# The first chunk of two closing graph layers: four target tiles over each four source tiles, in place of one target tile after another

### What does this kernel compute?

```python
x = _layernorm(x + _L0_gnn_ref(x, ..., src, dst, edge_type_8))       # attention
x = _layernorm(x + _L1_gnn_ref(x, src, dst, L1_gnn_W, L1_gnn_b))     # layer 0 of graph_layers
x = _layernorm(x + _L2_gnn_ref(x, edge_index, L2_gnn_weight, L2_gnn_bias))   # layer 1
x = _layernorm(x + _L3_gnn_ref(x, src, dst, 3125, 3125))             # layer 2

# the core of each plain layer
msgs = jnp.take(h, src, axis=0)
agg = jax.ops.segment_sum(msgs, dst, num_segments=n)
return agg * norm_in[:, None] + b
```

### What was edited?

`products` no longer waits for parts. In layers 0 and 2 the first chunk goes through a new function, `first_products`, which takes a chunk of source tiles as soon as its parts are there and runs all four target tiles over it. The number of products is the same.

```diff
                 for i in range(NT):
-                    if q.c == 0 and k == 0 and i % 4 == 0:
-                        pe.wait_ge(parts_ready, q.layer * QUADS + i // 4 + 1)
                     mm = pe.matmul(acc[q.no % 2][:, k].rearrange("p b d -> p (b d)"), matrix[:, j * P:(j + 1) * P, i],
                                    parts[q.layer % 2][:, i].rearrange("p b d -> p (b d)"), start=(i == 0), stop=(i == NT - 1))
                 if k == q.count - 1:
                     mm.then_inc(acc_ready, 1)
+
+            def first_products(q):
+                if q.no >= 2:
+                    pe.wait_ge(merged, q.no - 1)
+                for c in range(QUADS):
+                    pe.wait_ge(parts_ready, q.layer * QUADS + c + 1)
+                    for k in range(q.count):
+                        for i in range(4 * c, min(4 * c + 4, NT)):
+                            mm = pe.matmul(acc[q.no % 2][:, k].rearrange("p b d -> p (b d)"), matrix[:, k * P:(k + 1) * P, i],
+                                           parts[q.layer % 2][:, i].rearrange("p b d -> p (b d)"), start=(k == 0 and i == 0),
+                                           stop=(i == NT - 1), skip_group_check=True)
+                mm.then_inc(acc_ready, 1)
...
             for c in range(QUADS):
                 q = Chunk(0, c)
+                if c == 0:
+                    first_products(q)
+                    continue
                 if q.last:
                     turn_sums(Chunk(0, c - 1))
                 products(q, 0)
-                if c and not q.last:
+                if not q.last:
                     turn_sums(Chunk(0, c - 1))
                 if q.count > 1:
                     products(q, 1)
-                if c:
-                    times_w(Chunk(0, c - 1), w1)
+                times_w(Chunk(0, c - 1), w1)
...
             for c in range(QUADS):
                 q = Chunk(2, c)
+                if c == 0:
+                    first_products(q)
+                    continue
                 for k in range(q.count):
                     products(q, k)
```

### What does the profiler show before the change?

How to read it: one execution, slowest core, us unless ns; L and a number is a source line. 1 busy time by engine, 2 the same in 40 slices (tenths; PEclk the granted TensorE clock), 3 DMA queues, 4 the chain that set the end, 5 groups by cost and what they waited for, 6 DMA issues and landing times. The chain is left out here.

```text
span 1807.2 us, 33910 instructions
## 1 busy us (share of the span) xinstructions
PE 1328.3 (73%) x9910; PEld 1076.4 (60%) x9917; DVE 1486.8 (82%) x3361; ACT 858.2 (47%) x1704; POOL 1027.6 (57%) x1124
## 2 busy tenths in 40 slices
PE   2354526787887787887877777777777777688987
PEld 1122215666666666666666666666666664278977
DVE  6467755799999999999899999999999978845555
ACT  3765643454445545544455554445555443213540
POOL 1164347777777777777777777777777730000000
PEclk9687865699989999999899999999999978989989
DMA  4265566655566566565656566666666642900000
GB/s 106 13 238 209 240 264 172 176 172 172 173 176 173 176 174 177 172 175 169 175 165 176 173 177 174 176 177 173 181 180 175 176 97 96 371 1 2 2 2 19
DMA packets 95725, 279.91 MB, mean 155 GB/s; under 512 B 33626, under 2 KB 37695, under 8 KB 90870
## 3 DMA queue, kind: packets, MB, share of 16 engines
q0 software_dynamic: 56640, 165.84, 34.3%
q1 hardware_dynamic: 34786, 110.86, 16.2%
q10 hardware_dynamic: 4128, 1.05, 0.4%
HBM read 192.96 MB, written 84.71 MB: 154 GB/s over the span
## 5 line engine op out<-in xcount | busy, mean ns | idle before, releaser
L863 POOL DMA_INDIRECT att_ring<-message_table,l_msg_col x864 | 931.8, 1078 | 277.5 <-issue 260.3
L896 PE MATMUL att_part<-att_val,att_oh 128*128 128x265 f32 x1728 | 500.4, 438 | 184.6 <-ACT att_oh L1008 145.6
L896 PEld LDWEIGHTS att_part<-att_val,att_oh 128*128 128x128 f32 x1728 | 345.8, 210 | 278.8 <-ACT att_oh L1008 197.9
L961 ACT CAST att_windows<-att_cnt 128x500 f32 x405 | 232.5, 574 | 581.7 <-PE att_cnt L916 571.0
L886 PE MATMUL att_xd<-l_node,att_ohT 128*128 x1728 | 249.0, 289 | 32.3 <-issue 26.5
L1083 DVE TENSOR_TENSOR att_val<-att_ring,att_ex 128x1056 f32<-128x1056 f32 x216 | 269.7, 1249 | 0.9
L886 PEld LDWEIGHTS att_xd<-l_node,att_ohT 128*128 128x128 f32 x1728 | 221.7, 201 | 40.3 <-issue 40.1
L916 PE MATMUL att_cnt<-att_cell_h,att_lane_h 128*128 128x100 bf16 x1620 | 221.3, 268 | 0.0
L1072 DVE TENSOR_TENSOR g_sums<-g_sums,att_part 128x265 f32 x432 | 183.2, 424 | 39.9 <-PE att_part L896 26.8
L916 PEld LDWEIGHTS att_cnt<-att_cell_h,att_lane_h 128*128 128x128 bf16 x1620 | 145.5, 116 | 34.6 <-issue 9.4
L1008 ACT CAST att_oh<-att_oh 128x512 f32<-128x512 bf16 x216 | 142.8, 662 | 11.1 <-PE att_part L896 11.1
(11 more groups left out here) (354 smaller groups left out, 1808.2 us busy)
## 6 DMA issues: line engine op xcount, KB each, us to landing
matrix<-att_windows SPq DMA_DIRECT2D x81, 525.0 KB
message_table<-tab_row SPq DMA_DIRECT2D x25, 1476.0 KB, 6.1
tail_matrix<-matrix SPq DMA_DIRECT2D x8, 1950.0 KB, 17.2
att_ring<-message_table,l_msg_col POOLq DMA_INDIRECT x864, 3.5
tail_matrix<-matrix SPq DMA_DIRECT2D x2, 1975.0 KB, 27.6
att_brk<-breaks SPq DMA_DIRECT2D x27, 64.5 KB
rows<-prep_f SPq DMA_DIRECT2D x2, 816.0 KB
prep_w<-in_L_gnn_rel_weight ACTq DMA_DIRECT2D x2, 512.0 KB, 6.9
```

Of the source, the lines that this page charges most:

```text
L863: pool.indirect_dma_start(out=ring[:, t % RING, j, :], out_offset=None, in_=g.msg_dram[:, :], in_offset=bass.IndirectOffsetOnAxis(ap=g.msg ...
L896: m = pe.matmul(part[j][:, 0:OUTC], oh32[:, p % 2, 2 * j + h, :], val[:, p % 2, 2 * j + h, :], start=(h == 0), stop=(h == 1))
L961: act.copy(windows[:, bass.ds(at, BANKW)], cnt[r % 2][:, 0:BANKW]).then_inc(evacuated, 1)
```

### What were the times without the change?

| | before |
|---|---|
| time, median of three runs | 1805.66 us |
| the profiled execution's own time | 1809.14 us |
| its span in the trace | 1807.2 us |
| mean granted TensorE clock | 0.896 |
| PE busy, share of the span | 1328.3 us, 73% |
| DVE busy, share of the span | 1486.8 us, 82% |
| chain that ended last: PE, and line 1366 alone | 8%, 4% |
| products of line 1366 | 1250, 91.7 us busy |
| longest piece of the chain in layer 2 | 576 products of line 1366, 40.09 us from 1755.95 us |

### Faster or slower?

The edit hardly moved the run time (-0.36%).

After the change the kernel takes 1795.16 us, the median of 21 runs (1785.19 to 1803.56), beside 1800.08 us for the kernel before, taken 21 times as well (1794.46 to 1808.79). The ratio is 0.9964 with a 95% interval of 0.9949 to 0.9978: 0.36% faster, that is 0.0036 x 1800 = 6.5 us (4.0 to 9.2 us). The two medians themselves lie 4.92 us apart, inside that range.

The account below looks back on a forecast made before the run. TensorE, once it has the feature parts, was taken as the bound of both closing layers. From 1805.7 us, gains of 5.9 us (first layer) and 2.1 us (last layer) gave 1797.7, predicted as 1798 us, range 1793 to 1804 us.

Parts of the forecast that it names:

- a gain under 0.5%: Whole kernel: time within 0.5% of before, chance 0.62; faster by over 0.5% had 0.34, slower 0.04.
- the 75 products: First closing layer, first chunk: products run after the last part of the features, to be moved into TensorE's wait.
- TensorE bounds both layers once the parts are there: Both closing layers: TensorE waits for feature parts made four tiles at a time, then is the bound.
- nothing would be given back: To the end of both closing layers: TensorE is the path, VectorE is free for the earlier sum, both gains last.
- The gain of the last layer: Last closing layer, first chunk: 2.1 us earlier if the clock recovers, 0.7 us later at the low clock throughout.
- The gain of the first layer: First closing layer, first chunk: about 5.9 us earlier if the clock recovers, 3.1 us if it stays low.
- the end of the chunk: First closing layer: about 47 products done by 1592.8 us, the rest follow the parts, the last four end near 1596.6.
- The strongest way to a slower kernel: First chunks: some 56 switches between sums each drain a product, 0.23 us; 4.9 us more, 1811 us; slower had 0.04.

### Why was the prediction right, and which term was off?

The forecast was 1798 us, within 1793 to 1804, and most likely a gain under 0.5%. Measured were 1795.16 us and a gain of 0.36% (0.22 to 0.51%). The main cause is the overlap: most of the 75 products of the first chunk that came after the last part of the features in the first closing layer, and some in the last one, now run while VectorE and ScalarE make the parts. The number that shows it: with the new order kept, but a start only after the last part, the stretch from the first scaling of the features to the end rose from 210.27 to 221.29 us, 3.87 us above the kernel before the change.

- That TensorE bounds both layers once the parts are there, and that the 75 products stood on the path to the end, was right. The first merge of the first closing layer came 5.03 us earlier (15.42 to 10.39 us after the first scaling), and the last normalisation 7.15 us earlier (217.42 to 210.27 us).
- That nothing would be given back was right. From the first merge to the last product with the weights of layer 1, with all of the layer between the two in it, the kernel took 1751.52 - 1602.66 = 148.86 us before and 1729.79 - 1580.94 = 148.85 us after.
- The gain of the last layer was forecast at 2.1 us and was 2.11 us (44.55 to 42.44 us from the last product with weights to the sixth merge). In line with the forecast, 37 products in place of 25 ran in the first 3.8 us, and the 4.1 us after them had a mean clock of 0.98 in place of 0.55. That the two figures agree to a hundredth is luck: the same stretch in the old order took 45.16 us in another execution.
- The gain of the first layer was forecast at 5.9 us and was 5.03 us. The step that failed is the end of the chunk: the clock was to recover as it did before the change, so that about 47 products would be done 4.2 us into the stretch and the last four would end 0.4 us after the last part. In the changed kernel 35 products ran in the first 3.8 us, at the 1.2 GHz level (0.50), and the following 3.85 us had a mean of 0.79. A backlog was left when the last part came, and the chunk ended at 1580.83 us, 1.4 us after that part (1579.22 + 0.23 us). With TensorE kept busy ahead of the chunk, so that the clock was full from the first product, the merge came 9.82 us after the first scaling, and a run of the first layer's change alone, in which the clock came back sooner, had 9.82 us as well: a gain of 5.6 us. So the term is 5.0 to 5.6 us, by where the clock comes back. The other 0.3 us of the 5.9 were not there even at the full clock: the chunk then still ended 0.80 us after the last part, and not 0.4, because that part came only 0.80 us after the one before it, and 16 products at 0.066 us take 1.06 us.
- The strongest way to a slower kernel, a drain of 0.23 us at each of some 56 switches between sums, did not happen. Once the clock was back, 63 products ran in 4.10 us, 0.065 us each, at a mean clock of 0.98 and in the interleaved order with a switch after every fourth, beside 0.066 us in the old one.
- A rival was that a busier TensorE and its higher clock make the gain. With the waits of the old order filled with idle transposes the clock was 1.00 throughout, and the stretch to the end fell only from 217.42 to 215.08 us (the fills themselves lost up to 0.73 us of the gain); the new order, filled ahead of its first chunks, took 207.90 us. In the first layer the clock alone is a small share (0.6 us of the 5.03 as measured, 1.3 without the fills' own time); in the last layer the fills alone brought 1.63 of the 2.11 us, so there the two can't be told apart at the low clock, and at the full clock in both orders the new one was 42.92 - 40.75 = 2.17 us shorter.

The Trainium skill, in "TensorE: Matmul & The Clock Gate", section "The HAM clock gate (the "warmup" mystery)", says that the point at which TensorE leaves its low clock varies from run to run of the same kernel. The traces agree: the same first chunk had a mean clock of 0.79 in its second stretch of 3.85 us in one execution and of 1.00 in a like stretch of 3.70 us in another, of a kernel with the same code up to there. The first layer's gain was 5.03 us in the one and 5.6 us in the other.

Of the absolute time, 1798 was worked out from a median of three runs, 1805.66 us; over 21 runs the kernel before had 1800.08 us. The forecast difference, 8.0 us, is to be set beside the 7.15 us of the traces and the 6.5 us (4.0 to 9.2) of the timed runs. That 1798 lies only 2.8 us from the measured time is in part luck: the starting value was 5.6 us too high and the gain was forecast too large, and the two errors work against each other.

### What carries over to other kernels?

Where operands come in pieces and several sums need every piece, run all sums over each piece as it comes; what then stands after the last piece is one piece's work, with what is left of the piece before it, and not the work of all sums but one. Price it from the last piece on, and take the clock that the row shows for that very stretch: work moved into a wait ran at the 1.2 GHz level here (0.109 us a product against 0.066), and it still paid because the time was idle. Read a gain of a few microseconds between instants of the trace close to the change: the whole execution moved by 16.7 us in code that was the same.

In this kernel the four sums share one PSUM bank, and only the first product of all carries the start flag. The Trainium skill, in "PSUM — Partial Sum Buffer", section "The four PSUM rules", gives the reason: a product with the start flag clears the written marks of the whole bank, and so sums that are open together in one bank may have that flag once. No run here shows what a second flag would do.

### What did the runs show of the hardware that was not expected?

The same instructions met the full clock at different points in different executions. The first layer's chunk in the new order, from its first product, had 0.50 and then 0.79 in one execution, 0.55 and then 1.00 in another; the first chunk's end moved by 0.57 us with it. In the last layer, with the old order, the 4.1 us after the last part had 0.55 in one execution and 0.50 in another, and the 4.0 us after them 1.00 and 0.82; from the last product with weights to the sixth merge these two took 44.55 and 45.16 us. An effect of half a microsecond in a stretch that begins after an idle TensorE can't be read from one execution of each kernel.
